# Byte-digit one-hots laid out alike in the source counts, and the neighbour terms' table made by GpSimd during the first sort

**Trace summary.** How to read it: one execution, slowest core, us unless ns; L and a number is a source line. 1 busy time by engine, 2 the same in 40 slices (tenths; PEclk the granted TensorE clock), 3 DMA queues, 4 the chain that set the end, 5 groups by cost and what they waited for, 6 DMA issues and landing times.

```text
span 19673.4 us, 267135 instructions
## 1 busy us (share of the span) xinstructions
PE 9126.0 (46%) x63546; PEld 6808.2 (35%) x63547; DVE 16353.7 (83%) x22350; ACT 6238.3 (32%) x13799; POOL 12841.6 (65%) x13651
## 2 busy tenths in 40 slices
PE   0113101001016776603348887887888764327432
PEld 0113101001016665402235555555555543225322
DVE  9989999999998888816669999999999976665666
ACT  0001333333315553300015555555555553005200
POOL 0047777777777777777757777777777613760476
PEclk6556555555559997555568888888888855555555
DMA  1024444444422223713330000000001165245524
GB/s 19 0 56 31 32 34 32 33 30 32 33 26 59 48 48 87 244 31 84 84 39 13 13 13 13 13 13 13 13 13 13 12 174 177 79 72 196 159 79 69
DMA packets 1751554, 1095.95 MB, mean 56 GB/s; under 512 B 1217323, under 2 KB 1658124, under 8 KB 1750028
## 3 DMA queue, kind: packets, MB, share of 16 engines
q0 software_dynamic: 454272, 412.11, 17.5%
q1 hardware_dynamic: 1089532, 417.46, 8.5%
q10 hardware_dynamic: 207632, 265.14, 4.3%
HBM read 700.94 MB, written 391.12 MB: 56 GB/s over the span
## 4 chain that ended last, share of the span: by engine, by line
POOL 32%; DVE 25%; issue 16%; DMA 13%; DVEq 8%; PE 5%; ACT 1%; POOLq 0%; SPq 0%; ACTq 0%
POOL gat L779 16%; POOL pay L745 12%; DVE red L2504 12%; DMA srcs<-spread,nbx 9%; DVE srcs L2497 5%; DVEq L2503 4%; POOL srcs L801 4%; DMA spread<-srcs 3%; PE banks L1267 3%; DVE arena L1721 2%; DVE srcs L2493 2%; ACT srcs L1011 1%; DVEq L1791 1%; DVEq L2487 1%; PE banks L1353 1%
## 5 line engine op out<-in xcount | busy, mean ns | idle before, releaser
L779 POOL DMA_INDIRECT gat<-tab,nbr x3328 | 3330.8, 1001 | 2142.7 <-DMA nbr<-nbr_src 1128.6
L801 POOL DMA_INDIRECT srcs<-spread,nbx x2808 | 2655.2, 946 | 2305.0 <-DMA nbx<-from_src 1381.4
L779 POOL DMA_INDIRECT gat<-tab,pay x3328 | 3166.9, 952 | 1080.0 <-issue 816.2
L1411 PE MATMUL banks<-w2rows,dsts 128*128 128x384 f32 x6656 | 3030.9, 593 | 793.3 <-DVE srcs L2497 702.3
L745 POOL DMA_INDIRECT pay<-records,nbr x2560 | 2520.5, 985 | 795.3 <-issue 779.4
L1267 PE MATMUL banks<-srcs,hot 128*128 128x96 bf16 (+1 forms) x11232 | 1148.6, 279 | 2900.3 <-DMA srcs<-spread,nbx 2814.0
L2504 DVE TENSOR_REDUCE red<-srcs 128x160 f32<-128x2560 f32 x832 | 2346.3, 2820 | 75.8
L1196 PE MATMUL banks<-ident,arena 128*128 128x128 f32 x2240 | 429.8, 379 | 4206.5 <-DVE arena L1749 2792.2
L897 ACT COPY banks<-arena 128x1024 f32<-128x1024 f32 (+1 forms) x1508 | 1325.3, 880 | 2970.6 <-DVE arena L1749 1273.4
L2188 DVE TENSOR_TENSOR arena<-arena,banks 128x96 f32 (+2 forms) x2816 | 722.9, 257 | 1618.5 <-PE banks L1267 1344.0
L1267 PEld LDWEIGHTS banks<-srcs,hot 128*128 128x128 bf16 x11232 | 874.9, 134 | 3174.0 <-issue 1590.0
(11 more groups left out here) (383 smaller groups left out, 20253.1 us busy)
## 6 DMA issues: line engine op xcount, KB each, us to landing
spread<-srcs SPq DMA_DIRECT2D x936, 192.0 KB
dsts<-key_rows SPq DMA_DIRECT2D x234, 512.0 KB
spread<-srcs ACTq DMA_DIRECT2D x468, 204.0 KB
staged<-gat SPq DMA_DIRECT2D x416, 148.0 KB
gat<-staged ACTq DMA_DIRECT2D x416, 148.0 KB
dsts<-key_rows ACTq DMA_DIRECT2D x117, 512.0 KB
gat<-tab,nbr POOLq DMA_INDIRECT x3328
gat<-tab,pay POOLq DMA_INDIRECT x3328
```

The costliest lines, as they stand in the source:

```text
L779: pool.indirect_dma_start(out=gatv(s, GC[pas])[:, t, :], out_offset=None, in_=TAB[pas], in_offset=bass.IndirectOffsetOnAxis(ap=row, axis=0 ...
L801: pool.indirect_dma_start(out=chunk_rows(s, c)[:, q, :], out_offset=None, in_=rows, in_offset=bass.IndirectOffsetOnAxis(ap=nbx[:, r, s * X ...
L1411: last = t_.matmul(bank[1 + 2 * (p % 2) + h][:, 0:384], hid_rows[:, s % 2, 2 * p + h, :], w2rows[:, :], start=True, stop=True)
```

**Old kernel.**

| what | value |
|---|---|
| median of 3 runs | 19703.42 us |
| the profiled execution: its own time, its span | 19675.2 us, 19673.4 us |
| DVE busy | 16353.7 us (83%) |
| POOL busy | 12841.6 us (65%) |
| PE busy | 9126.0 us (46%) |
| mean granted PE clock | 0.669 |
| chain that ended last, by engine | POOL 32%, DVE 25%, issue 16%, DMA 13% |
| chain: the list of neighbours leaves for DRAM | at 1174.83 us |
| chain: the first wait for a gather by that list | at 1244.56 us |
| first sort, its min and max instructions | 200.73 us to about 1161 us |

**Task.**

```python
hp = jnp.einsum('nf,hfo->hno', h, w)            # 4 heads
a_src = jnp.einsum('hnf,f->hn', hp, fc_w[0, :32])
a_dst = jnp.einsum('hnf,f->hn', hp, fc_w[0, 32:])
e = leaky_relu(a_src[:, src] + a_dst[:, dst] + fc_b[0], 0.2)
att = segment_softmax(e, src)
out = segment_sum(att[:, :, None] * hp[:, dst, :], src).mean(heads) + bias
```

**Change tried.** The low digit's one-hots are laid out value by value (`l t`) as the high digit's are, both compare a 2-byte table `lane8` (a copy of the lanes' numbers, each 8 times) with the 2-byte digits, and two fills are cut to the part that the digits leave open. `vrow` and `t0` are made on GpSimd, behind its early work, with products and sums by halves; the sum over 32 features that DVE made by one reduction becomes additions of 16, 8, 4, 2 and 1 columns. DVE waits for the table at the end of its first sort.

```diff
         low_hot = [acc[:, 9200 + b * 1600:9200 + b * 1600 + DSTEP * DIGITS * DIGITS // 2].bitcast(BF16)
-                   .rearrange("p (g t l) -> p g t l", t=DIGITS, l=DIGITS) for b in range(2)]
+                   .rearrange("p (g l t) -> p g l t", t=DIGITS, l=DIGITS) for b in range(2)]
+        lane8 = acc[:, 3500:3500 + HIGH * DIGITS // 2].bitcast(BF16).rearrange("p (h t) -> p h t", t=DIGITS)
...
+        node_part = hot[:, :, :, :].rearrange("p b t n -> p (b t n)")[:, 0:W // 2 * F].rearrange("p (w c) -> p w c", c=F)
...
@@ gpsimd
+            def halve(total, terms):
+                wide = F // 2
+                while wide > 1:
+                    g.tensor_tensor(terms[:, :, 0:wide], terms[:, :, 0:wide], terms[:, :, wide:2 * wide], ALU.add)
+                    pool.drain()
+                    wide //= 2
+                return g.tensor_tensor(total, terms[:, :, 0], terms[:, :, 1], ALU.add)
+
+            pool.sem_inc(whr_used, 1)
+            for h in range(HEADS):
+                pool.wait_ge(whr_in, 16 * (h + 1))
+                for k in range(2):
+                    g.tensor_tensor(vtmp, whr, fcw[:, k * F:(k + 1) * F].rearrange("p (a c) -> p a c", a=1)
+                                    .to_broadcast([P, F, F]), ALU.mult)
+                    pool.drain()
+                    last = halve(vrow[:, k, h, :], vtmp)
+                    if k:
+                        last.then_inc(whr_used, 1)
+                    pool.drain()
+
+            t0 = tabx[:, :, :]
+            for h in range(HEADS):
+                for part in range(2):
+                    some = slice(part * W // 2, (part + 1) * W // 2)
+                    g.tensor_tensor(node_part, x[:, some, :], vrow[:, 1, h, :].rearrange("p (a c) -> p a c", a=1)
+                                    .to_broadcast([P, W // 2, F]), ALU.mult)
+                    pool.drain()
+                    halve(t0[:, some, F + 1 + h], node_part)
+                    pool.drain()
+            g.tensor_copy(t0[:, :, 0:F], x[:, :, :])
+            g.memset(t0[:, :, F:F + 1], 1.0).then_inc(tab_ready, 1)
...
@@ vector, source_counts
-                v.memset(high_w, -1.0)
-                v.memset(low_w, -1.0)
+                v.memset(high_w[:, TE:DGROUPS * DIGITS], -1.0)
+                v.memset(low_w[:, TE:DGROUPS * DIGITS], -1.0)
+                v.tensor_copy(lane8, iota[:, 0:HIGH].rearrange("p (h a) -> p h a", a=1).to_broadcast([P, HIGH, DIGITS]))
...
                     v.tensor_tensor(
                         high_hot[b],
-                        iota[:, 0:HIGH].rearrange("p (a h c) -> p a h c", a=1, c=1).to_broadcast([P, DSTEP, HIGH, DIGITS]),
+                        lane8.rearrange("p (a h) t -> p a h t", a=1).to_broadcast([P, DSTEP, HIGH, DIGITS]),
                         high_w[:, at].rearrange("p (g a t) -> p g a t", a=1, t=DIGITS).to_broadcast([P, DSTEP, HIGH, DIGITS]),
                         ALU.is_equal)
                     v.tensor_tensor(
                         low_hot[b],
-                        iota[:, 0:DIGITS].rearrange("p (a c l) -> p a c l", a=1, c=1).to_broadcast([P, DSTEP, DIGITS, DIGITS]),
-                        low_w[:, at].rearrange("p (g t a) -> p g t a", t=DIGITS, a=1).to_broadcast([P, DSTEP, DIGITS, DIGITS]),
+                        lane8[:, 0:DIGITS, :].rearrange("p (a l) t -> p a l t", a=1).to_broadcast([P, DSTEP, DIGITS, DIGITS]),
+                        low_w[:, at].rearrange("p (g a t) -> p g a t", a=1, t=DIGITS).to_broadcast([P, DSTEP, DIGITS, DIGITS]),
                         ALU.is_equal).then_inc(digits_hot, 1)
...
@@ vector, end of source_list
                 dve.wait_ge(nbr_sent, 16)
+                dve.wait_ge(tab_ready, 1)
...
@@ vector, ahead of source_list
-            dve.sem_inc(whr_used, 1)
-            for h in range(HEADS):
-                dve.wait_ge(whr_in, 16 * (h + 1))
-                for k in range(2):
-                    v.tensor_tensor(vtmp, whr, fcw[:, k * F:(k + 1) * F].rearrange("p (a c) -> p a c", a=1)
-                                    .to_broadcast([P, F, F]), ALU.mult)
-                    dve.drain()
-                    last = v.tensor_reduce(vrow[:, k, h, :], vtmp, AX.X, ALU.add)
-                    dve.drain()
-                v.tensor_copy(gm[:, 0, 0:1], iota[:, 0:1]).then_inc(whr_used, 1)
...
-            node_terms(1, lambda h: t0[:, :, F + 1 + h])
-            v.tensor_copy(t0[:, :, 0:F], x[:, :, :])
-            v.memset(t0[:, :, F:F + 1], 1.0).then_inc(tab_ready, 1)
```

More of the change, by code:

```diff
@@ L1157, in step @@
                                        high_hot[b][:, g_, :, :].rearrange("p h t -> p (h t)"),
-                                       low_hot[b][:, g_, :, :].rearrange("p t l -> p (t l)"),
+                                       low_hot[b][:, g_, :, :].rearrange("p l t -> p (l t)"),
                                        start=first and g_ == 0, stop=last and g_ == DSTEP - 1, skip_group_check=True)
@@ L1540, in source_counts @@
                 rows_ = HIGH * DIGITS
-                v.tensor_scalar(digit_same.rearrange("p (t l) -> p t l", l=DIGITS),
-                                iota[:, 0:DIGITS].rearrange("p (t a) -> p t a", a=1).to_broadcast([P, DIGITS, DIGITS]),
+                v.tensor_scalar(digit_same.rearrange("p (l t) -> p l t", t=DIGITS),
+                                iota[:, 0:DIGITS].rearrange("p (a t) -> p a t", a=1).to_broadcast([P, DIGITS, DIGITS]),
                                 digit[:, 0:1], None, ALU.is_equal)
@@ L1550, in source_counts @@
                 dve.drain()
-                v.tensor_reduce(digit_sum[0:rows_, :], digit_part[0:rows_, :].rearrange("p (t l) -> p l t", l=DIGITS),
+                v.tensor_reduce(digit_sum[0:rows_, :], digit_part[0:rows_, :].rearrange("p (l t) -> p l t", t=DIGITS),
                                 AX.X, ALU.add).then_inc(digits_kept, 1)
@@ L1963, in _ @@
             dve.wait_ge(loaded, 16 * N_LOADS)
-            dve.sem_inc(whr_used, 1)
-            for h in range(HEADS):
-                dve.wait_ge(whr_in, 16 * (h + 1))
-                for k in range(2):
-                    v.tensor_tensor(vtmp, whr, fcw[:, k * F:(k + 1) * F].rearrange("p (a c) -> p a c", a=1)
-                                    .to_broadcast([P, F, F]), ALU.mult)
-                    dve.drain()
-                    last = v.tensor_reduce(vrow[:, k, h, :], vtmp, AX.X, ALU.add)
-                    dve.drain()
-                v.tensor_copy(gm[:, 0, 0:1], iota[:, 0:1]).then_inc(whr_used, 1)
-            t0 = tab(C0)
             sq = acc[:, 0:W * F].rearrange("p (w c) -> p w c", c=F)
```

**Forecast.** DVE was taken as nearly always busy up to the first sort's end, with the chain running through that sort. About 100 us saved against 80 lost gave about 20 us less: 19685 us, 8 in 10 between 19630 and 19745.

**Effect.** About level: a run takes 0.15% less time than it did.

| | before | changed |
|---|---|---|
| median, 18 runs each | 19702.83 us | 19670.19 us |
| ratio, 95% interval | | 0.9985 [0.9978, 0.9991] |
| the profiled execution: its own time, its span | 19675.2, 19673.4 us | 19666.77, 19665.0 us |
| DVE busy | 16353.7 us | 16341.5 us |
| POOL busy | 12841.6 us | 13030.4 us |

The account below looks back on a forecast made before the run.

Parts of the forecast that it names:

- a microsecond of DVE before the sort's end reaches the end of the kernel: Up to the first sort's end DVE is nearly always busy, so a microsecond saved or lost there reaches the end.
- Removed, 65 us for vectors and table and some 5 for two fills: DVE's stretch between window table and sort, 121.46 to 186.55, goes (65 us), and two whole fills, some 5 us.
- Steps of the source counts at PE's pace, 30 us saved: DVE-bound steps of 3.11 us fall to 1.8 us, beside PE's 1.68; 23 steps save about 30 us.
- The price for a 2-byte comparison: In the source counts: 0.62 ns an element, from 965 ns for 1568; a step's 1768 + 1088 take about 1.75 us.
- the rival that the 2-byte form keeps the old speed: Source counts: no faster with both inputs in SBUF; with GpSimd at 2.7 ns, about 19745 us; no separate chance given.
- DVE and GpSimd take turns, at 1.8 to 2.4 ns an element, 80 us in all: GpSimd's 40800 elements beside DVE, sort included, cost DVE 75 to 100 us less its waits; 80 us taken.
- The 2.7 ns that the forecast read from a product of 192 elements: GpSimd's own four-byte product, per element; at this price its work costs DVE 110 us, the slower case.
- The forecast's other reading, 1.8 ns: Source-count steps beside GpSimd's 520-element products took 4.95 us instead of 3.11: two products cost DVE 1.84 us.
- The table is ready long before it is wanted: GpSimd's vectors, terms and copy end long before the sort does, so their length is not on the path.

**Why the prediction was right.**

The forecast was 19685 us, 18 us less than before, and the kernel took 19670.19, 33 us less (ratio 0.9985 [0.9978, 0.9991]).

**The main cause.** DVE is saved about 98 us ahead of the first sort's end. GpSimd's products and sums for the vectors and the terms run beside DVE's source counts and sort, and DVE stands still while GpSimd's instructions run (one comparison of the sort took 4.35 us behind a GpSimd product, where it takes 1.23). That takes 69 to 70 us back, and some 29 are left. With those products and sums left out (vectors and terms set to zero) the kernel took 19578.22 us, 68.8 less than the changed kernel in the same group of runs. With the one-hots and fills changed alone it took 38.4 us less than before; with the table moved alone 6.9 us more, within the scatter. So the measured gain is that of the 2-byte one-hots and the shorter fills; moving the table brings nothing.

**The forecast that a microsecond of DVE before the sort's end reaches the end of the kernel: held.** The list of neighbours left 29.05 us sooner and the kernel ended 33 us sooner; without the products and sums it left 98.2 us sooner and the kernel ended 103.7 us sooner. DVE's later idle time took nothing back.

**Removed, 65 us for vectors and table and some 5 for two fills: held.** The gap between window table and sort went from 65.09 to 0.08 us, and the one-hots began 6.5 us sooner. Some 14 of the 65 us were DVE's waits for the loads of the weights, which GpSimd has now.

**Steps of the source counts at PE's pace, 30 us saved: held, with a part lost again.** With the one-hots changed alone, 23 steps took 45.4 us instead of 76.6, 31.2 us saved. In the changed kernel they took 55.5, because GpSimd's products for the vectors run beside them. The price for a 2-byte comparison, taken from one that reads PSUM, was right for one that reads SBUF twice: 1768 elements took 1.08 us (0.61 ns each), at a distance of 1.0 us. So the rival that the 2-byte form keeps the old speed (1.98 us for the same elements) did not come about. The Trainium skill, "VectorE: DVE Perf Modes", has `tensor_tensor` on 16-bit data at two elements a cycle. By that rule and the page's clock of 0.96 GHz, 1768 elements are 884 cycles, an estimate of 0.92 us; the trace comes near it with its 1.0 us from one start to the next.

**DVE and GpSimd take turns, at 1.8 to 2.4 ns an element, 80 us in all: the mechanism held, the size was set too high.** 69 to 70 us were measured. This is the mis-sized term, and some 10 of the 15 us between forecast and result; another 3.5 us are those by which the kernel's gain exceeds that of the list (32.6 against 29.1), and their cause stays open. Two things made the term too high.

The first is the price of an element. These rows of the changed kernel have GpSimd at products of 1024 elements and a sum of 32 while DVE works little:

```profile
79.76 2.00 POOL L748 TENSOR_TENSOR arena<-arena,fcw 128x1024 f32<-128x1024 f32 x1
...
85.92 0.24 POOL L742 TENSOR_TENSOR vrow<-arena 128x32 f32<-128x32 f32 x1
```

The product has 1.95 ns an element, and eight more rounds of 3087 elements delayed the list by 48.7 us, 1.97 ns an element. The 2.7 ns that the forecast read from a product of 192 elements were too high for long ones: 0.24 us for 32 elements says that every instruction has a fixed part, which weighs more in 192 elements than in 1024. By an estimate from the two rows it is 0.18 us, with 1.77 ns for each element, which gives 0.52 us for 192 elements; 0.527 were measured. The forecast's other reading, 1.8 ns, came from steps of the source counts slowed by one product and one sum of 520 elements each, not by two products; 1.95 ns is not far from it.

The second is how much costs DVE nothing. At 1.95 ns the 40800 elements are 80 us, so the forecast's 80 us left nothing for that, though it had named DVE's waits. Beside the kernel with the one-hots changed alone, where GpSimd makes none of this, it is seen where the 10 us are. From the last step to the end of the window table that kernel took 15.27 us and the changed one 15.29, although GpSimd made some 3900 elements in it, 7.7 us at 1.95 ns. DVE waits for PE there (5.80 us) or reads PSUM, and the four reads that end the table took 3.37 us beside GpSimd and 3.36 without. In the 23 steps GpSimd made some 6000 elements, 11.8 us, and DVE lost 10.0. In the sort, up to the list's leaving, it lost all of it: 61.9 us (1050.96 against 989.08) for the remaining 30800 elements, 60.1 us, and GpSimd's copy.

**The table is ready long before it is wanted: held.** GpSimd was done at 249.4 us, and the list left at 1145.78. But "in time" did not mean "free": with the eight rounds of terms done twice the table was still ready over 800 us before the list left, and the list left 48.7 us later. With the second time on one partition of 128, a 128th of the bytes, it was 50.3 us. So the two engines do not share the memory's bandwidth here; one stands while the other works.

**What to carry to other kernels.**

Work moved from DVE to GpSimd is a saving only where DVE isn't then running instructions that take turns with GpSimd's: here those with two inputs in SBUF. Price it as GpSimd's own time (here 1.95 ns per four-byte element of a product or sum) taken from DVE, however long the other engine has room, and set it against DVE's price (1.1 ns an element and pass: a product of 3136 elements took 3.43 us before): here 65 us moved came back as about as much. What is free is what falls where DVE waits or reads PSUM. Look for the loss not in idle time but in the mean duration of unchanged instructions (1233 ns before, 1486 changed); and take the two halves of a change apart, since one of them may carry all of the gain.

**What the runs showed of the hardware.**

- The length of these GpSimd products and sums does not depend on their partitions: 1568 elements took 4283 ns on one partition and 4321 on 128 in the same kernel, waits included, and eight rounds on one partition delayed the list by 50.3 us, where eight on 128 took 48.7.
- Turns are taken with some one-input instructions of DVE too: a shift of 3125 four-byte elements (0.57 ns each, half of what a product takes) took 1.79 us alone and 2.68 beside GpSimd's sums in the changed kernel. The Trainium skill, "SBUF — State Buffer", under who interferes with whom, counts such forms (copy, cast, `tensor_scalar` in a two-port mode) among those that can contend with GpSimd, and the trace agrees.

```profile
100.84 10.61 POOL L739 TENSOR_TENSOR arena<-arena 128x512 f32<-128x512 f32 x4
104.04 2.68 DVE L1923 TENSOR_SCALAR arena<-dsts 128x3125 int32<-128x3125 int32 x1
```

- Small GpSimd instructions between DVE's long ones mostly wait, so GpSimd's busy time is not what DVE loses: four sums of 512, 256, 128 and 64 elements took 10.61 us there, but 3.88 us where DVE worked little. DVE's three long instructions beside them took 4.42, 2.68 and 3.84 us, and 3.42, 1.79 and 3.42 without GpSimd's products and sums, 2.3 us less together.

```profile
81.91 3.88 POOL L739 TENSOR_TENSOR arena<-arena 128x512 f32<-128x512 f32 x4
```
